# One phase for certificate, composed weights, decision and output, with the statistics made in the core loop

### What does this kernel compute?

```python
def _L1_attn_ref(x):                       # x: (16, 128, 1024)
    f = jnp.fft.rfft(xh, axis=-1)
    corr = jnp.fft.irfft(f * jnp.conj(f), n=L, axis=-1)
    weights, delay = jax.lax.top_k(corr, top_k)
    tmp_corr = jax.nn.softmax(weights, axis=-1)
    ...
    delays_agg = jnp.sum(pattern * tmp_corr[..., None], axis=-2)
...
h = _L0_tok_ref(...)
h = h + _L0_attn_ref(_layernorm(h, axis=-1), ...)
h = h + _L0_ffn_ref(_layernorm(h, axis=-1), ...)
h = h + _L1_attn_ref(_layernorm(h, axis=-1))
h = h + _L1_ffn_ref(_layernorm(h, axis=-1), ...)   # x @ W_base.T + b + 0.5 * sum of masked rank-32 and rank-8 updates
```

### What was edited?

The lag, shift and output phases become one `tail_phase`. The row statistics leave the lag loop for the core loop (`stats_done`, one call per step, and one behind the last step). The certificate's loop keeps `fold_tile`, `differences` (one tile ahead), `extremes` (three tiles behind); `base` and `compose` follow it, with `decide` between them on DVE; the basis and the base weights are held whole in SBUF; four of the 16 low parts move from POOL to DVE; the first output tile is normalised before the blocks are composed. The bodies of `decide` and `rolls` are those of the shift phase.

```diff
-def core_phase(nc, d, cst, s4d_out, qkv_out, HO, down, uplo, upr, d_a, wohi, wolo):
+def core_phase(nc, d, cst, s4d_out, qkv_out, HO, down, uplo, upr, d_a, wohi, wolo, done):
...
+                def stats_done(i):
+                    dve.wait_ge(s_out, 2 * i - 4)
+                    dve.wait_ge(s_m3, 2 * i - 5)
+                    V.tensor_copy(nop[:, 1:2], eps[:, :])
+                    for half in range(2):
+                        last = V.bn_stats(st3[:, half, :], h3[:, bass.ds(i - 3, 1), half * 512:half * 512 + 512])
+                    last.then_inc(s_l3, 1)
+                    dve.wait_ge(s_l3, i - 2)
+                    V.tensor_copy(nop[:, 2:3], eps[:, :])
+                    V.bn_aggr(mv3[:, :], st3[:, :, :]).then_inc(s_m3, 1)
+                    dve.wait_ge(s_m3, 2 * i - 4)
+                    V.tensor_copy(done[:, bass.ds(i - 3, 1), :].rearrange("p c v -> p (c v)"), mv3[:, :]).then_inc(s_m3, 1)
...
                         if s == 1 and z.lora:
                             normalise(i)
+                        if s == 2 and z.done:
+                            stats_done(i)
...
                 steps(dve, body)
+                stats_done(C + 2)
...
+        with nc.sbuf_tensor("basis", [P, KC, L], F32) as basis:
+            pass
...
+        ON_DVE = (3, 7, 11, 15)
...
+        def block_of(w, u):
+            half, k = divmod(u, KC)
+            return w[:, k, half * 512:half * 512 + 512]
+        def bank_of(u):
+            return 4 + (u + 2) % 4
...
+                for t, name in ((fwd, "fwd"), (inv, "inv")):
+                    sp.dma_start(t[tuple([slice(None)] * len(t.shape))], d[name]).then_inc(d_c, 16)
+                for e in range(EF):
+                    for t, name in ((co0, "L1_ffn_coefs0"), (m0, "L1_ffn_mask0"), (co1, "L1_ffn_coefs1"), (m1, "L1_ffn_mask1")):
+                        sp.dma_start(t[:, :, e, :], d[name][e, :, :].rearrange("(k o) r -> o k r", o=P)).then_inc(d_co, 16)
+                for k in range(KC):
+                    sp.dma_start(basis[:, k, :], d["basis"][k * P:(k + 1) * P, :]).then_inc(d_ba[k // 4], 16)
+                sp.dma_start(enc[0:R0, :], d["L1_ffn_enc0"]).then_inc(d_en, 16)
+                sp.dma_start(enc[R0:RR, :], d["L1_ffn_enc1"]).then_inc(d_en, 16)
+                for u in range(0, NU, 4):
+                    for j in range(4):
+                        sp.dma_start(block_of(wt, u + j), d["L1_ffn_W_base"][((u + j) % KC) * P:((u + j) % KC + 1) * P, (u // KC) * 512:(u // KC) * 512 + 512]).then_inc(d_wt[u // 4], 16)
...
+                    pool.wait_ge(s_mf, 1)
+                    G.tensor_tensor(co0[:, :, :, :], co0[:, :, :, :], mf0[:, :, :, :], ALU.mult)
+                    G.tensor_tensor(co1[:, :, :, :], co1[:, :, :, :], mf1[:, :, :, :], ALU.mult).then_inc(s_c, 1)
+                    pool.wait_ge(s_c, 2)
+                    G.tensor_tensor(ws[:, :, 0:R0], co0[:, :, 0, :], co0[:, :, 1, :], ALU.add)
+                    G.tensor_tensor(ws[:, :, R0:RR], co1[:, :, 0, :], co1[:, :, 1, :], ALU.add).then_inc(s_c, 1)
+                    pool.wait_ge(s_c, 3)
+                    G.tensor_tensor(ws[:, :, 0:R0], ws[:, :, 0:R0], co0[:, :, 2, :], ALU.add)
+                    G.tensor_tensor(ws[:, :, R0:RR], ws[:, :, R0:RR], co1[:, :, 2, :], ALU.add).then_inc(s_ws, 1)
...
+                for t in range(C):
+                    add_squares(t)
+                    if t == 0:
+                        deviations()
+                    if t == 11:
+                        coefficients()
+                deviation(0, 0)
+                for u in range(KC):
+                    if u not in ON_DVE:
+                        low_block(u)
+                for u in range(KC, NU):
+                    if u == 13:
+                        deviation(0, 1)
+                    if u not in ON_DVE:
+                        low_block(u)
+                pool.wait_ge(d_b, 16)
...
+                def decide():
+                    dve.wait_ge(s_red, C)
+                    dve.wait_ge(s_dev, 1)
...
+                    V.tensor_scalar(flag[:, :], flag[:, :], CLEAR, None, ALU.is_lt).then_inc(s_flag, 1)
+                    V.tensor_scalar(scale[:, :], rstds[:, :], 1.0, None, ALU.add)
+                    V.scalar_tensor_tensor(shift[:, :], rstds[:, :], -1.0, means[:, :], ALU.mult, ALU.mult)
+                    link(V.memset(ex[:, :, :], 0.0))
+                    dve.wait_ge(s_flagT, 1)
+                    link(V.tensor_reduce(one[:, :], ps[0:1, B_T, 0:P], AX.X, ALU.max))
+                    link(V.tensor_copy(onei[:, :], one[:, :]))
...
+                    general = dve.value_load(onei[0:1, 0:1], min_val=0, max_val=1)
+                    with dve.If(general > 0):
...
+                        dve.wait_ge(s_ba, KC)
...
+                def add_block(u):
+                    if u % 4 == 0:
+                        dve.wait_ge(d_wt[u // 4], 64)
+                    dve.wait_ge(s_wm, u + 1)
+                    V.tensor_tensor(block_of(wt, u), ps[:, bank_of(u), :], block_of(wt, u), ALU.add).then_inc(s_we, 1)
+                def low_block(u):
+                    dve.wait_ge(s_whi, u + 1)
+                    V.tensor_tensor(block_of(wlo, u), block_of(wt, u), block_of(whi, u).bitcast(F32), ALU.subtract).then_inc(s_wld, 1)
...
+                V.memset(z[:, :, K1:K1 + 1], 0.0)
+                differences(0)
+                for t in range(C + 3):
+                    if t < C:
+                        fold_tile(t)
+                    if t + 1 < C:
+                        differences(t + 1)
+                    if t >= 3:
+                        extremes(t - 3)
+                decide()
+                rolls()
+                norm(0, 0)
+                normalise(0, 0)
+                for u in range(NU):
+                    add_block(u)
+                    if u - 2 in ON_DVE:
+                        low_block(u - 2)
+                    if u == KC + 2:
+                        low_x(0, 0)
+                low_block(NU - 1)
+                norm(0, 1)
+                normalise(0, 1)
+                low_x(0, 1)
                 def body(i):
-                    if isinstance(i, int) and i == 0:
-                        norm(0, 0)
-                        low_x(0, 0)
-                        norm(0, 1)
-                        low_x(0, 1)
-                        return
...
                     for p in range(2):
                         norm(i, p)
+                        normalise(i, p)
                         add(i - 1, p)
                         low_x(i, p)
...
+                def base(k):
+                    if k == 0:
+                        pe.wait_ge(s_ws, 1)
+                    if k % 4 == 0:
+                        pe.wait_ge(d_ba[k // 4], 64)
+                    for half in range(2):
+                        last = M(ps[0:RR, B_W + half, :], ws[:, k, :], basis[:, k, half * 512:(half + 1) * 512], start=(k == 0), stop=(k == KC - 1))
+                    last.then_inc(s_ba, 1)
...
+                def compose(u):
+                    half, kc = divmod(u, KC)
+                    if u == 0:
+                        pe.wait_ge(d_en, 32)
+                        pe.wait_ge(s_wfe, 1)
+                    if u == 2:
+                        pe.wait_ge(s_red, C)
+                    if u >= 4:
+                        pe.wait_ge(s_we, u - 3)
+                    M(ps[:, bank_of(u), :], enc[:, kc * P:(kc + 1) * P], wf[:, half * 512:half * 512 + 512], start=True, stop=True).then_inc(s_wm, 1)
...
+                    if isinstance(i, int) and i == 0:
+                        if p == 0:
+                            pe.wait_ge(s_wlo, 6 * half + 6)
+                            pe.wait_ge(s_wld, 2 * half + 2)
+                            pe.wait_ge(s_we, NU - 1 + half)
...
-                transposes(0, 0)
+                for t in range(C + 2):
+                    if t < C:
+                        fold_transposes(t)
+                    if 1 <= t <= C:
+                        forward(t - 1)
+                    if t > C:
+                        base(0)
+                    if t >= 2:
+                        inverse(t - 2)
+                for k in range(1, 4):
+                    base(k)
+                flag_row()
+                for k in range(4, KC):
+                    base(k)
+                for u in range(NU):
+                    compose(u)
+                    if u == KC:
+                        transposes(0, 0)
...
+                for t in range(C + 1):
+                    if t < C:
+                        evict(t)
+                    if t >= 1:
+                        squares(t - 1)
+                    if t == 12:
+                        masks()
+                act.wait_ge(s_d, 1)
+                A(ex[:, :, :], ex[:, :, :], ACT.Exp).then_inc(s_e, 1)
+                evict_base()
+                for u in range(NU):
+                    high_block(u)
+                    if u == KC + 1:
+                        evict_x(0, 0)
```

(182 more changed lines are left out.)

469 lines of the change are left out of this document (99 added, 370 removed).

### What does the profiler show before the change?

How to read it: one execution, slowest core, us unless ns; L and a number is a source line. 1 busy time by engine, 2 the same in 40 slices (tenths; PEclk the granted TensorE clock), 3 DMA queues, 4 the chain that set the end, 5 groups by cost and what they waited for, 6 DMA issues and landing times. The chain is left out here.

```text
span 1275.4 us, 19218 instructions
## 1 busy us (share of the span) xinstructions
PE 1095.6 (86%) x6299; PEld 877.2 (69%) x6299; DVE 810.8 (64%) x1739; ACT 563.0 (44%) x1789; POOL 408.7 (32%) x370
## 2 busy tenths in 40 slices
PE   2369999999992799999999999999477564999998
PEld 1258888888881577777777777777354452888887
DVE  5787686776634677777777777775535544545443
ACT  6464434444203777677776777765021211101100
POOL 0554454554421232323232333322021324222220
PEclk8579999999996999999999999999589776999999
DMA  7113323222266111111111111200250111010111
GB/s 255 33 42 107 107 76 106 93 87 104 93 146 136 44 52 43 41 41 42 51 43 41 41 41 51 59 23 19 20 178 17 49 34 34 33 49 33 49 49 50
DMA packets 76358, 83.37 MB, mean 65 GB/s; under 512 B 26336, under 2 KB 53472, under 8 KB 76304
## 3 DMA queue, kind: packets, MB, share of 16 engines
q1 hardware_dynamic: 76304, 82.70, 20.9%
HBM read 53.32 MB, written 29.36 MB: 65 GB/s over the span
## 5 line engine op out<-in xcount | busy, mean ns | idle before, releaser
L704 POOL TENSOR_TENSOR pr<-pr,rsum 128x512 f32<-128x512 f32 x128 | 133.2, 1040 | 312.4 <-DVE rsum L737 312.4
L1062 ACT ACTIVATE pr<-ps,mx 128x128 f32<-128x128 f32 x512 | 181.1, 377 | 12.0 <-DVE mx L732 12.0
L458 PE MATMUL ps<-whi,xhi 128*128 128x512 f32 x384 | 151.9, 396 | 0.6 <-DVE xlo L281 0.6
L460 PE MATMUL ps<-whi,xlo 128*128 128x512 f32 x384 | 150.5, 392 | 0.0
L459 PE MATMUL ps<-wlo,xhi 128*128 128x512 f32 x384 | 150.5, 392 | 0.0
L730 DVE TENSOR_TENSOR ps<-ps,mask 128x512 f32<-128x512 f32 x128 | 89.4, 698 | 86.9 <-PE ps L895 86.3
L1056 ACT ACTIVATE pT<-ps 128x512 f32<-128x512 f32 x128 | 77.1, 603 | 124.3 <-PE ps L902 123.7
L201 POOL TENSOR_TENSOR qkv<-qkv,rp 128x512 f32<-128x512 f32 (+1 forms) x48 | 65.8, 1370 | 160.1 <-DVE rp L304 159.3
L1062 ACT ACTIVATION_READ_ACCUMULATOR pr<-ps,mx 128x1 f32 x512 | 111.7, 218 | 0.0
L928 PE MATMUL ps<-wohi,ohi 128*128 128x512 f32 x256 | 101.5, 397 | 2.8 <-DVE uplo L756 1.6
L1659 PE MATMUL ps<-weffhi,xhi 128*128 128x512 f32 x256 | 102.4, 400 | 1.4 <-DVE xlo L1605 1.4
(11 more groups left out here) (257 smaller groups left out, 2374.3 us busy)
## 6 DMA issues: line engine op xcount, KB each, us to landing
qkv_out<-qkv SPq DMA_DIRECT2D x48, 256.0 KB, 2.0
s4d_out<-ST SPq DMA_DIRECT2D x16, 512.0 KB, 3.2
x<-s4d_out SPq DMA_DIRECT2D x16, 512.0 KB, 3.3
q<-qkv_out SPq DMA_DIRECT2D x32, 256.0 KB, 2.5
h<-s4d_out SPq DMA_DIRECT2D x16, 512.0 KB, 4.0
out<-o SPq DMA_DIRECT2D x16, 512.0 KB, 2.6
wraw<-in_L_attn_Wq SPq DMA_DIRECT2D x1, 4096.0 KB, 18.7
woraw<-in_L_attn_Wo SPq DMA_DIRECT2D x8, 512.0 KB, 11.9
```

The source lines that it names most:

```text
L458: M(out, xhi[:, k, :], whi[:, k, n], start=(k == 0), stop=False)
L460: last = M(out, xlo[:, k, :], whi[:, k, n], start=False, stop=(k == KC - 1))
L704: G.tensor_tensor(tile, tile, rsum[:, (s - 1) % 2, :].unsqueeze(2).to_broadcast([P, 4, T]), ALU.mult).then_inc(s_pn, 1)
L1062: last = A(pr[:, g % 2, j, :], ps[:, B_S + g % 2, j * T:(j + 1) * T], ACT.Exp, bias=mx[:, g % 2, j:j + 1], scale=-1.0, accum_out=rsum[:, g ...
```

### How fast was the old version?

| what | value |
|---|---|
| time, median of 3 runs (lowest to highest) | 1280.33 us (1279.23 to 1281.01) |
| the profiled execution: time, span | 1277.23 us, 1275.4 us |
| busy: PE, DVE, ACT, POOL | 86%, 64%, 44%, 32% |
| granted PE clock, mean (1 is 2.4 GHz) | 0.931 |
| last write of the core loop to H ends | 914.27 us |
| lag phase: first instruction, last one | 914.63, 1065.92 us |
| shift phase (decision): first, last | 1066.27, 1072.78 us |
| output phase: first product, end of the span | 1080.76, 1275.4 us |
| granted clock 960 to 990, 990 to 1050 us | 1.00, 0.66 to 0.84 |

### Did it help?

Run time went down by 4.9%.

| kernel | median us (lowest to highest) | ratio to before, 95% interval |
|---|---|---|
| before | 1279.78 (1277.99 to 1281.01) | 1 |
| after | 1217.63 (1217.23 to 1218.30) | 0.9514 (0.9499 to 0.9529) |

A forecast was written before the change was run, and what follows sets the result against it. No engine was full for 166 us behind the core loop; with the circle broken, PE was to bind there. 61 us gained, 5 us lost in the core loop and 1 or 2 us given back: 1223 us, range 1208 to 1240.

The forecast's parts named there:

- PE sets the turn once the extremes are three behind, about 3.4 us a tile: Certificate's loop: with the waiting circle broken, PE binds at about 3.4 us a tile with its waits; 17 turns are 58 us.
- load: Before the certificate's loop: constants, formerly loaded last, are loaded first and cost about 5 us.
- slow start: Start of the certificate's loop: 6 us more until the clock is up.
- the coefficients' stall: Certificate's loop: the coefficients on POOL may hold one tile back for 4 us.
- The base slices take 14 us and cover decision and branch: Behind the certificate's loop: eight slices of 1.72 us, 14 us, hide decision, first norm, second barrier and the branch's 4 us.
- The blocks take 1.5 us for the eviction and about 14, paced by POOL's low parts: Behind the base slices: 1.5 us of eviction, then about 14 us of blocks paced by the twelve low parts left to POOL.
- The middle shrinks from 166 to about 105 us: Between core loop and first output product: about 105 us instead of 166, 61 us gained.
- The statistics cost the core loop 5 us: Core loop: about 1.9 us more DVE in each of 14 steps; 0.4 us a step taken to reach PE, 5 us in all.
- The products stay at 195 us, 1 or 2 less: Output products: their 195 us stay; a warmer start gives back 1 or 2 us.
- The way to the other side: Core loop: delayed masks sink the clock, 14 steps lose 5 us each, tail turns at 6 us; near 1290 us; slower 0.03.

### Why was the prediction right, and which of its terms were not?

The main cause of the measured 62 us, with 36.4 us of them, is that two circles between PE and DVE in the certificate's loop were opened. In the first, DVE took the extremes of a tile as soon as its inverse was done and only then folded the next tile, for which PE waited: with the extremes alone moved to three tiles behind, the old kernel gained 11 us (1267.4), and the new kernel with the extremes moved back to two behind took 1245.6 instead of 1217.6 us. In the second, two blocks of the composed weights stood in each later turn: PE's block products, DVE's additions, then difference, statistics and fold of the next tile, for which PE waited 4.5 us; in that wait the granted clock fell to 0.50. With the blocks moved behind the loop too, the old kernel took 1242.0 us, 25.4 us less again. The remaining 24.3 us between that kernel and the new one were read from the traces, and no run isolates them. 14.6 us are barriers, decision and norm that now run beside other work. 7.4 us are the first forward product, 14.2 us behind the core loop there and 6.8 in the new kernel, which loads its constants first, the last tile's statistics (2.2 us) included. 3.7 us lie between it and the first block, and against them stand 3.7 us by which the output products became slower. Of the 2 us left, 1.6 are a core loop that ended later in that execution (915.9 us).

Point by point:

- *PE sets the turn once the extremes are three behind, about 3.4 us a tile.* Right in kind and a little too high: 3.09 us, with PE busy for 10.00 of 10 us. The certificate's loop, forecast at 73 us with load, slow start and the coefficients' stall, took 59.3 us (916.5 to 975.8). The slow start was 1 us in this execution and not 6: the clock was up by the second tile. The coefficients on POOL lengthened two turns by 2.1 us together, not by 4.
- *The base slices take 14 us and cover decision and branch.* Right: 7 of the 8 ran from 975.8 to 988.3, with the branch inside.
- *The blocks take 1.5 us for the eviction and about 14, paced by POOL's low parts.* This step failed. They took 29.2 us (988.3 to 1017.5), paced by PE at half clock: the granted clock fell to 0.50 at 991.4 us, 1.8 us behind the first block product, with PE busy without a gap. The products over 40 rows brought that: padded with zeros to 128 rows, the same sixteen blocks kept the granted clock at 1.00, the first output product followed after 16.0 us, and the kernel took 1206.35 us. The trace of the kernel before does not set the short rows apart from a pause: there two blocks at a time ran at 1.00 (991.3 to 993.3 us), and the clock fell at 994.3, while PE stood idle behind them. The forecast took this low clock for a part of the old loop and gave it no term in the blocks.
- *The middle shrinks from 166 to about 105 us.* It did, to 103.3 by the same measure, but that is luck: two errors of 14 us cancel, the loop forecast too long and the blocks too short.
- *The statistics cost the core loop 5 us.* No cost shows: the last write of H ended at 914.27 us before and 914.25 after, in executions whose core loops differ by up to 3 us of themselves (914.3 to 915.9 us in four kernels without the statistics there, 914.3 to 917.0 in four with them). Within a step, the mask behind the new statistics began 0.75 us later (655.43 against 653.89 us, less the 0.79 us by which the next masks differ too). The mask after it stood on time again, and PE was busy for 29.3 of the 30 us from 640 to 670 in both. So DVE's idle time of 1.04 us at that place was not all the slack; the work queued ahead of PE gave the rest. Put back into the certificate's loop, the statistics cost the kernel 5.8 us.
- *The products stay at 195 us, 1 or 2 less.* This term missed too: 198.4 us. The start was no warmer: they began at a granted clock of 0.50, as before. And the program's new layout puts the weights at byte 84384 of a partition, 32 past a multiple of 64; with them and most other buffers moved up by 32 bytes, a tile of the output took 11.77 instead of 12.06 us and the kernel 1213.74 us. This error and that of the core loop, about 5 us each, cancel as well, so the total of 1223 us came nearer to 1217.6 than its terms did.

The way to the other side, by which the clock would sink in the core loop and the turns stay at 6 us, did not come in any part.

On the clock, the Trainium skill, TensorE: Matmul & The Clock Gate, Part 1: The HAM clock gate, states that the array runs at half rate by default and that a monitor of how busy PE has been lifts it. The two levels agree with the windows here (0.50 and 1.00), and so does the fall while PE stood idle in the old block turns. Through the new blocks, busy as the profile counts it is not what decided: PE was busy for 10.00 of 10 us at 0.50, and for 8.86 of 10 us at 1.00 when they were padded.

### What carries over to other kernels?

When one engine waits for another in turn after turn, write the loop's waits out as a circle and look for every consumer on it: taking the first of two off it bought 11 us here, the second 25 more. A stage whose PE is busy all the time may still run at half clock; look at the granted clock beside the busy share, and where the products contract over few rows, try them padded with zeros. After a change of the memory layout, compare the pace of untouched instructions, since a shifted start can take back some of the gain (2.4% of the output products' time here).

### What did the runs show of the hardware that was not expected?

- Products over 40 of 128 rows, back to back and with 1.25 us of pause ahead of them, ran at a granted clock of 1.00 for their first 1.8 us and then at 0.50 to their end, 28 us behind the first; the products over 128 rows that followed had 0.50 for 4.5 us more. Over 128 rows, with the same pause, the clock stayed at 1.00. The base products, 128 rows into 40 columns, ran at 1.00.
- With the moving operand of 512 columns 32 bytes past a multiple of 64, a product of the output took about 6 ns more (12.06 against 11.77 us for 48 products and 8 transposes); the run that shows it moved other buffers too, but no other operand of these products. The Trainium skill, SBUF — State Buffer, Operand start alignment, states that an operand must start at a multiple of its element size, as a rule of what is legal; the start at 84384 was that, and still slower. Starts at multiples of 64 and 128 ran alike here, 11.77 and 11.80 us.
- DVE's difference of two halves of a tile in SBUF took 0.69 us alone, 1.22 us beside an addition of POOL (943.21 to 944.65 in the kernel with the statistics put back) and 1.78 us beside POOL's low parts in the old block turns. A fold took 0.93 us instead of 0.41 in the same way. Both stretched operations fell into every second turn of that kernel: 1.05 us together, the step between its turns of 3.51 and 4.55 us.
